# Two units' sums moved from ScalarE to VectorE beside the silu of z, and the first FFN rows split later

## The chip, the cores and the metric

One Trainium2 chip, all 8 of its cores, each with its own quarter of one of two sequences. The metric is device time in microseconds of the slowest core; lower is better.

## The reference

A Mamba block and a feed-forward block with ternary weights, each with a residual and a layer norm behind it. Input: 2 sequences of 4096 tokens of width 512.

```
x, z   = split(h @ in_proj_w.T)                  # 1024 channels each
x      = silu(causal_conv4(x) + conv_b)
dt,B,C = split(x @ x_proj_w.T)                   # 64, 16, 16
dt     = softplus(dt @ dt_proj_w.T + dt_proj_b)
state[t] = exp(dt*A) * state[t-1] + dt*B*x       # 16 states per channel
y      = (sum over states of state*C + x*D) * silu(z)
h1     = layernorm(h + y @ out_proj_w.T)
f      = relu(h1 @ q(W1).T + b1) @ q(W2).T + b2  # q: to -1, 0, 1 by mean(|W|)
out    = layernorm(h1 + f)
```

## The kernel before

Each core first computes the state that the tokens ahead of its own would leave (the first half of the span), then its own 1024 tokens in two chunks of 512, then the FFN in two chunks of 512. All instructions of all engines are written out by hand in order, with semaphores between the engines; tables say at which slot of an engine's queue each extra piece of work stands. The change touches only tables of the last chunk.

**The unit.** A chunk has 64 units: 4 pairs of channel blocks (256 channels) times 16 states. For unit u and its two halves k = 0 and 1:

- ScalarE makes the decay exp(dt*A) of the next unit, u+1, half k (`decay`, line 1090), into one of two PSUM buffers. It may start only when the scan that read this buffer last has ended.
- GpSimd saves the last state of unit u-2 (`save_state`, line 941), then multiplies dt*x by B into one of two buffers (line 1039). The product of unit u waits for the scans of unit u-2, whose buffer it overwrites; a gate (line 900, x times silu(z)) follows it in some units (48 to 51, 54, 55).
- VectorE scans half 0, then half 1 (`scan`, line 1491).
- TensorE transposes the states, four matmuls for each half (`transpose_h`, line 1970), into PSUM. The transposes of unit u wait until the copy of unit u-1 in the same buffer has been read.
- The product with C, half by half: for most units by ScalarE (`scale_by_c`, line 1103, two instructions for each half), whose results TensorE then transposes and sums into y (`sum_over_n`, line 1976); for the units in `LAST_BY_DVE` by VectorE, which multiplies and adds into a buffer of its own (`add_by_c`, line 1506 for the first of a pair of channel blocks, four instructions of line 1512 for a later one), and TensorE has no sum for that unit.

**Slots.** ScalarE and TensorE number slots 2u+k. On ScalarE slot 2u+k is: decay(u+1, k), the product with C of unit u-1, half k, and then whatever the tables put there, the roundings (`SPLIT_HI_AT`) ahead of the silu of z (`LAST_SILU_Z_AT`). VectorE has three points in each unit: 3u ahead of its first scan, 3u+1 between its scans, 3u+2 behind them. Each engine works strictly in this order, so what waits holds up all behind it.

**The silu of z** (`silu_z`, line 1165): a table load, four silus of 128x1024, and a table load back (line 1073).

**The first FFN rows.** In units 42 and on TensorE transposes four blocks of normalised rows (`XT_ROWS_AT`, line 1941); ScalarE rounds each block to a shorter format (`split_hi`, line 1171, tile `xhi`); VectorE subtracts that from the block, which gives the remainder (`split_lo`, line 1563, tiles `xlo` and `xlo_rest`, at `SPLIT_LO_AT`). The FFN's first matmuls (line 2241) use both. Blocks 0 and 2 share one PSUM bank, 1 and 3 another. When the remainders are made, the banks take the halves of the output projection (`HALF_AT`, line 1931, two row blocks of six matmul steps each, 2 matmuls a step), which VectorE adds to the residual ahead of the scans of units 57 and 58 (`half_residual`, line 1533); then come two more blocks (`OPEN_AT`, units 58 to 63). Ahead of unit 48's sum TensorE waits for VectorE's skip (line 1518, x*D), which stands behind unit 51's scans and empties the y banks.

The wait that ties ScalarE's decay to VectorE, and the one that ties the remainder to ScalarE:

```
def decay(c, u, j):
    k = 2 * u + j
    wait(act, scanned, c, SCANS, k - 1)
...
def split_lo(it, k, rows):
    dve.wait_ge(hi_ready, it * KM + k + 1)
```

Of the kernel before, what the change touches and what calls it, by code (L numbers as in the profile page):

```python
# [64 lines left out]
NP = NB // 2  # L65
BY_DVE = (1, 3, 9, 12, 17, 38, 39, 45, 47, 54, 57, 60)
BY_ACT = tuple(u for u in range(UNITS) if u not in BY_DVE)
LAST_BY_DVE = (3, 9, 17, 38, 45, 54, 57)
LAST_BY_ACT = tuple(u for u in range(UNITS) if u not in LAST_BY_DVE)
HALVES = 2 * UNITS  # L70
H_SLOT = [u % 3 for u in range(UNITS - 4)] + [1, 0, 2, 1]
# [59 lines left out]
SILU_Z_AT = 117  # L131


LAST_ADD_AT = {15: 3, 34: 9, 59: 17, 121: 38, 141: 45, 169: 54, 179: 57}
ADD_AT = {8: 1, 15: 3, 34: 9, 43: 12, 59: 17, 121: 38, 124: 39, 141: 45, 146: 47, 169: 54, 179: 57, 185: 60}
CONV_AT = {59: ((0, 1),), 66: ((0, 2),), 67: ((0, 3),), 70: ((1, 1),), 71: ((1, 2),), 73: ((1, 3),), 78: ((2, 1),),
           79: ((2, 2),), 81: ((2, 3),), 84: ((3, 1),), 85: ((3, 2), (3, 3)), 88: ((4, 1),), 90: ((4, 2),),
# [21 lines left out]
             (72, 73, 74, 75), (80, 81, 82, 83))  # L159
TOTAL_AT = 32  # L160
EARLY_PARTS = NB - 2
XT_ROWS_AT = {0: (84,), 1: (85,), 2: (88,), 3: (90,)}
HALF_AT = {2: (96, 97, 98, 100, 108, 109), 3: (101, 102, 103, 104, 110, 111)}
OPEN_AT = {0: (116, 117, 118, 119, 120, 121), 1: (122, 123, 124, 125, 126, 127)}


def last_slots():
    slots = {}
    for kind, table in (("o", dict(enumerate(OUT_AT))), ("total", {0: (TOTAL_AT,)}), ("z", dict(enumerate(LAST_Z_AT))),
                        ("xt", XT_ROWS_AT), ("half", HALF_AT), ("end", OPEN_AT)):  # L170
        for i, ats in table.items():
# [4 lines left out]

LAST_SLOTS = last_slots()
LAST_TAKE_Z = {8: 0, 42: 1, 46: 2, 58: 3, 64: 4, 72: 5, 78: 6, 86: 7}
LAST_SILU_Z_AT = 87
LAST_GATE_AT = {3: (6,), 4: (7,), 48: (0,), 49: (1,), 50: (2,), 51: (3,), 54: (4,), 55: (5,)}  # L180
LAST_SKIP_AT = {7: ((3, 0),), 8: ((3, 1),), 56: ((0, 0),), 57: ((0, 1),), 104: ((1, 0), (1, 1)), 155: ((2, 0), (2, 1))}
LAST_STATS_AT = {35: (0,), 41: (1,), 52: (2,), 58: (3,)}
# [1 line left out]
LAST_NORM_AT = {50: (0,), 51: (1,), 52: (2,), 53: (3,)}  # L184
STORE_X1_AT, LOAD_X_AT, ROWS_AT = 33, 37, 40
HALF_READ_AT = {171: 2, 174: 3}
SPLIT_HI_AT = {86: (0, 1), 91: (2,), 93: (3,)}
SPLIT_LO_AT = {135: (0, 1), 142: (2,), 145: (3,)}
THRESHOLDS_AT = 55
EARLY_BELOW_AT = {107: 0, 113: 4}  # L190
EARLY_QUANTISE_AT = {110: 0, 116: 4}
# [169 lines left out]
def layer(nc, x_pre, mask, x_tm, x_cm, w_in, conv_w, conv_b, w_xp, w_dt, b_dt, a_log, d_skip, w_out, b_rows, x1, w1, b1, w2, b2, out):  # L361
    ctx = ExitStack()
    with ctx:
# [261 lines left out]
        def by_dve(c):  # L625
            return LAST_BY_DVE if c.j == CHUNKS - 1 else BY_DVE

# [443 lines left out]
        def _(act):  # L1071
# [89 lines left out]
            def silu_z(c):  # L1161

                wait_read(act, "z", c, NB - 1)
                for q in range(NP):
                    nc.scalar.activation(z[:, pair(q), :], z[:, pair(q), :], ACT.Silu).then_inc(z_ready, 1)
                load_ln_exp()
# [15 lines left out]
            def norm_apply(p, tb):  # L1182

                wait(act, shift_ready, p, 1, 1)
                nc.scalar.activation(xres[:, tb, :], xres[:, tb, :], ACT.Identity, bias=shift[:, tb:tb + 1],
                                     scale=rstd[:, tb:tb + 1]).then_inc(x1_ready, 1)
# [143 lines left out]
            def chunk(c, is_first, is_last):  # L1330
                p, f = c.near(-1), c.near(1)
                for u in range(UNITS):
                    for k in range(2):
# [37 lines left out]
                        if is_last:  # L1371
                            for k in SPLIT_HI_AT.get(at, ()):
                                if k == 0:
# [5 lines left out]
                        if is_last:  # L1379
                            for tb in LAST_NORM_AT.get(at, ()):  # L1380
                                norm_apply(p, tb)
                        if at == (LAST_SILU_Z_AT if is_last else SILU_Z_AT):
                            silu_z(c)
# [47 lines left out]
        def _(dve):  # L1431
# [128 lines left out]
            def split_lo(it, k, rows):  # L1560

                dve.wait_ge(hi_ready, it * KM + k + 1)
                nc.vector.tensor_tensor(xlo[k], rows[:, :], xhi[:, k, :].bitcast(F32), ALU.subtract).then_inc(lo_ready, 1)
# [22 lines left out]
            def quantise(n):  # L1586

                dve.wait_ge(below_ready, QUANTISE_ORDER.index(n) + 1)
                nc.vector.scalar_tensor_tensor(wq[n][:, :], raw[n][:, :], thr[:, n // KM, 0:1], below[:, :],
                                               ALU.is_gt, ALU.subtract).then_inc(quantised, 1)  # L1590
# [106 lines left out]
            def chunk(c, is_first, is_last):  # L1697
                p, f = c.near(-1), c.near(1)
                def between(at):
                    add_at = LAST_ADD_AT if is_last else ADD_AT  # L1700
                    if at in add_at:
# [29 lines left out]
                    if not is_first:  # L1731
# [12 lines left out]
                        if at in EARLY_QUANTISE_AT:  # L1744
                            quantise(EARLY_QUANTISE_AT[at])
                        for k in SPLIT_LO_AT.get(at, ()):
                            split_lo(0, k, G[LAST_BANK["xt", k]])
# [598 lines left out]
```

## Time and profile before

| | us |
|---|---|
| median of 3 runs | 1528.02 |
| lowest, highest | 1462.28, 1577.01 |
| the profiled execution, its own time | 1462.34 |
| its span on the slowest core (4), first to last instruction | 1460.6 |
| spans of the 8 cores | 1452.2 to 1460.6 |

TensorE (PE) is busy for 1328.7 us of that span, VectorE (DVE) 1236.4, ScalarE (ACT) 1040.4, GpSimd (POOL) 543.5. Times in the rows below are microseconds from the span's start. A row of a timeline gives the start, the time from the first start to the last end, engine, line, operation, tiles and shapes, the count of instructions merged, and in brackets the idle time of the engine ahead of it with what ended it. Instructions of one engine overlap a little, so the next one starts shortly ahead of the recorded end.

### The profile page before, as it was taken

What the parts mean: (1) busy time and instruction counts of PE and PEld (TensorE: products, weight loads), DVE (VectorE), ACT (ScalarE), POOL (GpSimd) and SP (SyncE); (2) the same over time, 40 slices, a digit from 0 to 9 for tenths busy, and PEclk for the clock granted to TensorE, in tenths of its full rate; (3) what the DMA queues carried; (4) which work ended last, traced back from release to release, by engine and by line L of the source; (5) the groups of instructions that cost most, each with busy time, mean ns of one, the idle gap of its engine ahead of it and who ended that gap; (6) DMA issues with size and microseconds to landing.
All of it is one profiled execution on the core that took longest, in us unless ns stands there. A gap on an engine that the chain in (4) does not pass through costs nothing.

```text
span 1460.6 us, 22901 instructions; the slowest of 8 cores (1452.2 to 1460.6 us)
## 1 busy us (share of the span) xinstructions
PE 1328.7 (91%) x8556; PEld 732.3 (50%) x8556; DVE 1236.4 (85%) x1242; ACT 1040.4 (71%) x1684; POOL 543.5 (37%) x486
## 2 busy tenths in 40 slices
PE   7889899999999999999989976999879888689997
PEld 3434334444344444444433345676566665567875
DVE  5687979999989899998997878998889888686654
ACT  3567857978778688786786858889888797771221
POOL 3220211202112122021120258887799798670000
PEclk9969989999999999999999988999989999899999
DMA  5310201111112010110000015333245464110101
GB/s 140 91 43 30 74 15 59 44 52 51 37 37 66 23 59 16 59 51 15 30 1 31 2 56 175 102 116 102 74 136 157 153 196 144 59 44 1 58 15 44
DMA packets 53934, 97.00 MB, mean 66 GB/s; under 512 B 6368, under 2 KB 10592, under 8 KB 53824
## 3 DMA queue, kind: packets, MB, share of 16 engines
q1 hardware_dynamic: 53824, 95.54, 21.2%
q8 instruction: 69, 1.13, 0.3%
q14 instruction: 41, 0.34, 0.1%
HBM read 91.26 MB, written 4.26 MB: 65 GB/s over the span
## 4 chain that ended last, share of the span: by engine, by line
PE 47%; DVE 25%; ACT 9%; issue 9%; POOL 7%; DMA 2%; DVEq 0%; SPq 0%; ACTq 0%; POOLq 0%
DVE pre_p L1641 9%; PE psum L2104 8%; PE psum L2118 8%; PE psum L2036 7%; DVE h L1491 5%; POOL dbu L1039 5%; PE psum L2241 4%; PE psum L2267 4%; PE psum L1970 3%; PE psum L2061 3%; PE psum L1976 2%; DVE pre_x L1602 2%; ACT ch L1103 2%; ACT pre_p L1267 2%; PE psum L1860 2%
## 5 line engine op out<-in xcount | busy, mean ns | idle before, releaser
L1641 DVE TENSOR_TENSOR pre_p<-pre_p,psum 128x2048 f32<-128x2048 f32 x192 | 437.2, 2278 | 65.7 <-ACT pre_p L1267 62.6
L1267 ACT ACTIVATE pre_p<-psum 128x1024 f32<-128x1024 f32 x384 | 372.3, 1024 | 109.0 <-PE psum L2104 107.5
L1491 DVE TENSOR_TENSOR_SCAN h<-psum,carry,dbu 128x512 f32<-128x512 f32 x256 | 316.6, 1270 | 47.9 <-ACT psum L1090 30.5
L1039 POOL TENSOR_TENSOR dbu<-dtx,bb 128x1024 f32<-128x1024 f32 x128 | 304.1, 2376 | 2.2 <-DMA bb<-b_rows 1.8
L2104 PE MATMUL psum<-diag_a,pre_r 32*128 32x512 f32 x1536 | 257.3, 661 | 11.5 <-ACT pre_p L1267 7.6
L1970 PE MATMUL psum<-ident,h 128*128 128x128 f32 x1024 | 163.9, 291 | 56.6 <-ACT ch L1103 32.1
L1090 ACT ACTIVATE psum<-dt,aneg 128x512 f32<-128x512 f32 x256 | 180.7, 708 | 44.2 <-DVE h L1491 41.9
L1103 ACT ACTIVATE ch<-psum,ct 128x256 f32<-128x256 f32 x436 | 185.0, 486 | 36.2 <-PE psum L1970 36.0
L2118 PE MATMUL psum<-pre_p,pre_z 128*32 128x256 f32 x3072 | 193.9, 395 | 15.7 <-DVE pre_p L1641 15.7
L2036 PE MATMUL psum<-pre_xt,win 128*128 128x387 f32 x512 | 188.8, 513 | 13.1 <-DMA pre_xt<-x_pre 5.8
L962 POOL TENSOR_TENSOR pre_e<-pre_e,pre_rounded 128x384 f32<-128x384 f32 x64 | 69.4, 1085 | 352.2 <-ACT pre_e L1259 352.2
L1970 PEld LDWEIGHTS psum<-ident,h 128*128 128x128 f32 x1024 | 126.3, 150 | 118.6 <-issue 47.4
L2118 PEld LDWEIGHTS psum<-pre_p,pre_z 128*32 128x32 f32 x3072 | 92.3, 112 | 131.3 <-issue 51.9
L2036 PEld LDWEIGHTS psum<-pre_xt,win 128*128 128x128 f32 x512 | 95.0, 195 | 112.8 <-issue 42.4
L1602 DVE SCALAR_TENSOR_TENSOR pre_x<-pre_xz,cw,pre_x 128x384 f32<-128x384 f32 x192 | 130.1, 679 | 15.2 <-ACT pre_xz L1199 10.7
L2104 PEld LDWEIGHTS psum<-diag_a,pre_r 32*128 32x128 f32 x1536 | 78.2, 188 | 112.4 <-issue 88.3
L969 POOL TENSOR_TENSOR pre_x<-pre_x,pre_r 128x384 f32<-128x384 f32 x64 | 63.1, 985 | 172.8 <-DVE pre_r L1622 172.8
L1976 PEld LDWEIGHTS psum<-ident,ch 128*128 128x128 f32 x872 | 105.0, 146 | 32.1 <-issue 30.3
L1976 PE MATMUL psum<-ident,ch 128*128 128x128 f32 x872 | 118.4, 281 | 2.5 <-DVE x L1518 2.5
L1860 PE MATMUL psum<-xt,win 128*128 128x512 f32 x192 | 98.7, 615 | 3.1 <-ACT z L1159 2.2
L1406 ACT ACTIVATE hr<-psum,b1c 128x512 f32<-128x512 f32 x32 | 22.1, 689 | 99.6 <-PE psum L2241 99.6
L1193 ACT ACTIVATE pre_x<-psum,cb,cw 128x384 f32<-128x384 f32 x64 | 42.9, 671 | 59.8 <-PE psum L2036 59.8
(140 smaller groups left out, 1591.2 us busy)
## 6 DMA issues: line engine op xcount, KB each, us to landing
bb<-b_rows SPq DMA_DIRECT2D x128, 256.0 KB, 3.7
win<-w_in SPq DMA_DIRECT2D x96, 256.0 KB, 2.6
piece<-w SPq DMA_DIRECT2D x8, 1024.0 KB, 5.9
raw<-w SPq DMA_DIRECT2D x8, 1024.0 KB, 7.0
pre_xt<-x_pre SPq DMA_DIRECT2D x7, 774.0 KB, 5.2
wout<-w_out SPq DMA_DIRECT2D x8, 256.0 KB, 5.8
xres<-x_tm SPq DMA_DIRECT2D x2, 1024.0 KB, 7.1
x<-xres SPq DMA_DIRECT2D x2, 1024.0 KB, 6.2
```

Of the source, the lines that this page charges most:

```text
L1039: nc.gpsimd.tensor_tensor(dbu[:, u % 2, :, :], dtx[:, pair(q), :], bb[:, u % BB_RING:u % BB_RING + 1, :].to_broadcast([P, 2, TC]), ALU.mul ...
L1090: nc.scalar.activation(DA[j][:, :], dt[:, c.par, i, :], ACT.Exp, scale=aneg[:, i, n:n + 1])\
L1103: ins = nc.scalar.activation(ch[:, b % 2, tb, :], HT[k][:, tb % 2, :], ACT.Copy, scale=ct[:, c.par, tb, n:n + 1])
L1267: nc.scalar.activation(to, ARG_HALF[half], ACT.Exp).then_inc(exp_done, 1)
L1491: nc.vector.tensor_tensor_scan(h[:, H_SLOT[u], j, :], DA[j][:, :], dbu[:, u % 2, j, :], carry[:, c.par, n, i:i + 1], ALU.mult, ALU.add).th ...
L1602: nc.vector.scalar_tensor_tensor(x_out, pre_xz[b % XZ_RING][:, back:back + PRE_T], cw[:, i, KC - 1 - back:KC - back], x_out, ALU.mult, ALU ...
L1641: nc.vector.tensor_tensor(weights, weights, dtx_t.unsqueeze(2).broadcast_to([P, 4, NS, ROWS]), ALU.mult)\
L1970: ins = nc.tensor.transpose(HT[k][:, tb % 2, j * P:(j + 1) * P], h[:, H_SLOT[u], j, tb * P:(tb + 1) * P], ident[:, :])
L1976: return nc.tensor.matmul(Y[j][:, tb * P:(tb + 1) * P], src, ident[:, :], start=begins and tb == 0, stop=False, is_transpose=True, skip_gr ...
L2036: ins = nc.tensor.matmul(bank[:, 0:PRE_T + HALO], win[:, b % 2, k, :], pre_xt[m % 2][:, k, :], start=(k == 0), stop=(k == KM - 1))
L2104: ins = nc.tensor.matmul(ARG[part][:, :], pre_r[m % 2][rows, i, blk * P:(blk + 1) * P], diag_a[rows, i, :, :].rearrange("p n c -> p (n c)" ...
L2118: ins = nc.tensor.matmul(ACC[n % 4 * ROWS:(n % 4 + 1) * ROWS, 0:2 * P], pre_z[:, b % 2, n, column:column + ROWS], pre_p[:, slot:slot + 2, ...
```

## The change

In the last chunk VectorE makes the product with C of units 43 and 44 and no longer that of unit 45, which goes to ScalarE. The silu of z moves by one slot, behind the first decay of unit 45. The transposes of the four row blocks, their roundings and their remainders move to later slots, each rounding to one of its own, all behind the silu. The output halves move to later slots by one to four.

```
-LAST_BY_DVE = (3, 9, 17, 38, 45, 54, 57)
+LAST_BY_DVE = (3, 9, 17, 38, 43, 44, 54, 57)
-LAST_ADD_AT = {15: 3, 34: 9, 59: 17, 121: 38, 141: 45, 169: 54, 179: 57}
+LAST_ADD_AT = {15: 3, 34: 9, 59: 17, 121: 38, 134: 43, 136: 44, 169: 54, 179: 57}
-XT_ROWS_AT = {0: (84,), 1: (85,), 2: (88,), 3: (90,)}
-HALF_AT = {2: (96, 97, 98, 100, 108, 109), 3: (101, 102, 103, 104, 110, 111)}
+XT_ROWS_AT = {0: (88,), 1: (90,), 2: (94,), 3: (96,)}
+HALF_AT = {2: (99, 100, 101, 103, 110, 111), 3: (104, 105, 106, 107, 112, 113)}
-LAST_SILU_Z_AT = 87
+LAST_SILU_Z_AT = 88
-SPLIT_HI_AT = {86: (0, 1), 91: (2,), 93: (3,)}
-SPLIT_LO_AT = {135: (0, 1), 142: (2,), 145: (3,)}
+SPLIT_HI_AT = {91: (0,), 93: (1,), 96: (2,), 98: (3,)}
+SPLIT_LO_AT = {138: (0,), 140: (1,), 145: (2,), 148: (3,)}
```

## Rows read from the trace of the kernel before

**Rows 1.** The page: TensorE's busy time, share of the span, instructions.

```profile
PE 1328.7 (91%) x8556; PEld 732.3 (50%) x8556; DVE 1236.4 (85%) x1242; ACT 1040.4 (71%) x1684; POOL 543.5 (37%) x486
```

**Rows 2.** Windows, end of the last chunk: stretch, length, busy by engine, granted clock, DMA.

```profile
1225.00:1250.00 25.00, 16.92 (x97) 13.15 (x96) 14.79 (x14) 21.95 (x40) 12.52 (x12) 0.77 0.20 64
1250.00:1275.00 25.00, 19.45 (x114) 15.94 (x113) 19.89 (x21) 17.57 (x38) 22.26 (x18) 0.85 0.21 63
1275.00:1300.00 25.00, 20.24 (x133) 14.99 (x132) 22.17 (x23) 18.14 (x38) 21.12 (x18) 1.00 0.23 75
1300.00:1325.00 25.00, 25.00 (x143) 17.96 (x142) 12.62 (x12) 14.54 (x32) 7.56 (x6) 1.00 0.00 1
1325.00:1450.00 125.00, 124.20 (x526) 96.77 (x525) 76.20 (x118) 26.84 (x43) 0.00 (x0) 1.00 0.07 26
```

**Rows 3.** ScalarE's timeline around the silu of z.

```profile
1237.22 0.61 ACT L1171 ACTIVATE xhi<-psum 128x512 fp32r<-128x512 f32 x1
...
1238.58 0.69 ACT L1090 ACTIVATE psum<-dt,aneg 128x512 f32<-128x512 f32 x1
1239.20 0.83 ACT L1103 ACTIVATE ch<-psum,ct 128x256 f32<-128x256 f32 x2
1240.05 1.28 ACT L1165 ACT_TABLE_LOAD   x1
1241.34 3.90 ACT L1165 ACTIVATE z<-z 128x1024 f32<-128x1024 f32 x4
1245.25 1.28 ACT L1073 ACT_TABLE_LOAD   x1
1246.55 0.69 ACT L1090 ACTIVATE psum<-dt,aneg 128x512 f32<-128x512 f32 x1
```

**Rows 4.** VectorE's timeline, units 44 to 59.

```profile
1239.30 1.28 DVE L1491 TENSOR_TENSOR_SCAN h<-psum,carry,dbu 128x512 f32<-128x512 f32 x1 [2.51 <-ACT psum L1090]
...
1247.44 2.46 DVE L1491 TENSOR_TENSOR_SCAN h<-psum,carry,dbu 128x512 f32<-128x512 f32 x2 [5.67 <-ACT psum L1090]
...
1255.48 1.27 DVE L1491 TENSOR_TENSOR_SCAN h<-psum,carry,dbu 128x512 f32<-128x512 f32 x1
1256.67 0.66 DVE L1563 TENSOR_TENSOR xlo_rest<-psum,xhi 128x512 fp32r<-128x512 f32 x1
...
1260.20 3.62 DVE L1491 TENSOR_TENSOR_SCAN h<-psum,carry,dbu 128x512 f32<-128x512 f32 x3
...
1268.63 2.46 DVE L1491 TENSOR_TENSOR_SCAN h<-psum,carry,dbu 128x512 f32<-128x512 f32 x2 [1.24 <-POOL dbu L1039]
...
1290.28 0.66 DVE L1533 TENSOR_TENSOR xres<-psum,xres 128x512 f32<-128x512 f32 x1
...
1298.52 1.63 DVE L1512 SCALAR_TENSOR_TENSOR ya<-psum,ct,ya 128x256 f32<-128x256 f32 x4
```

**Rows 5.** GpSimd's timeline: save of unit 47, product of unit 49, gate.

```profile
1258.60 0.19 POOL L941 TENSOR_TENSOR carry<-h,ones_pair 128x2 f32<-128x2 f32 x1 [2.20 <-DVE h L1491]
1258.75 2.37 POOL L1039 TENSOR_TENSOR dbu<-dtx,bb 128x1024 f32<-128x1024 f32 x1
1261.07 1.28 POOL L900 TENSOR_TENSOR x<-x,z 128x512 f32<-128x512 f32 x1
```

**Rows 6.** TensorE's timeline, unit 44 to the FFN's first matmul.

```profile
1248.14 1.09 PE L1970 MATMUL psum<-ident,h 128*128 128x128 f32 x4 [6.53 <-ACT ch L1103]
...
1271.87 1.22 PE L1976 MATMUL psum<-ident,ch 128*128 128x128 f32 x8 [2.53 <-DVE x L1518]
...
1288.71 0.63 PE L1970 MATMUL psum<-ident,h 128*128 128x128 f32 x4 [0.82 <-DVE ya L1506]
...
1290.48 1.02 PE L1931 MATMUL psum<-wout,x 128*128 128x512 f32 x2
...
1299.52 0.63 PE L1970 MATMUL psum<-ident,h 128*128 128x128 f32 x4 [2.98 <-DVE ya L1512]
...
1321.15 0.48 PE L2241 MATMUL psum<-xhi,wq 128*128 128x512 f32 x1
```

## The prediction

> **What bounds the kernel now.** I read the page's busy times first: TensorE is busy for 91% of the span [rows 1], so a change counts by what it does to TensorE's time and gaps. Then the windows over the end of the last chunk [rows 2]: between 1225 and 1275 TensorE is busy 16.92 and 19.45 of 25 us, at a granted clock of 0.77 and 0.85; between 1300 and 1325 it is busy all 25.00, and in the FFN after it 124.20 of 125, both at clock 1.00. The edits lie between 1235 and 1293, in the loose part, and what they are worth is how far they move the start of the tight part. TensorE's rows show that start: the transpose of unit 58 at 1299.52, which had waited 2.98 for VectorE's sum of unit 57; from there to the FFN's first matmul at 1321.15 it has no gap [rows 6]. Next I read the timelines of ScalarE, VectorE and GpSimd backwards from there. The chain is: the silu block (two table loads with four silus between them, 1240.05 to 1246.55) [rows 3], behind which VectorE sat idle for 5.67 [rows 4]; units 45 to 47 on VectorE; from the end of unit 47's scans GpSimd, whose save, product and gate take about 3.7 per unit [rows 5]; VectorE's skip, for which TensorE waited 2.53 at 1271.87 [rows 6]; and the sum of unit 54, which releases TensorE at 1288.71.
>
> I write T(u) for the transposes of unit u, D(u,k) for its decays, C(u,k) for ScalarE's product with C. Times are those of the profiled execution; of 1462.34 us, 1460.6 are the span. I use 0.03 to 0.20 for a hand-over between engines (D(44,1) ends at 1239.27 and its scan starts at 1239.30; D(45,0) ends at 1247.24 and its scan starts at 1247.44) [rows 3, 4].
>
> **Step 1, ScalarE up to the silu.** Two roundings leave slot 86: they and the wait between them took 1237.22 to 1238.58. D(44,1) follows the take of z directly, at 1237.22 instead of 1238.58; C(42,1) at 1237.84; D(45,0), with no product of unit 43 behind it, comes ahead of the silu, from 1238.57 to 1239.26. The table load starts at 1239.27 instead of 1240.05. The block takes 6.50, so D(45,1) runs from 1245.77 to 1246.46. The rows show each load at 1.28 with the next instruction 0.01 to 0.02 behind it [rows 3], and I go by that. The Trainium skill (ScalarE: Activation LUTs, What ACT_TABLE_LOAD costs) has a drain of some 1.38 us beside each load of 1.28; if such drains appeared only now, two of them would put 2.76 on everything below, 1468.5 in all; the trace before shows none.
>
> **Step 2, VectorE beside the silu.** The second scan of unit 44 starts at 1237.94 instead of 1239.30, and VectorE is free at 1239.14. The sum of a unit is four instructions, 1.63 (line 1512) [rows 4]. Unit 43's is done by 1240.75, the first scan of unit 45 by 1242.0, unit 44's sum by 1243.6. T(43) and T(44), on which they wait, need C(42,1) (done 1238.7) and unit 43's sum, so they are there in time. VectorE then idles 2.9 for D(45,1); the second scan of unit 45 starts at 1246.49 where it stood at 1248.64 (one scan, 1.20, behind 1247.44). The 3.2 us of added sums cost nothing: the silu hides them, and without that cover each would cost 1.63. The sum of unit 45, which stood between units 46 and 47, goes. So far: 2.15 earlier.
>
> **Step 3, roundings 0 and 1.** The remainder of row block 0 now stands ahead of unit 46's first scan and needs its rounding, which is queued on ScalarE behind D(46,1), and that waits for the second scan of unit 45 (it overwrites that scan's buffer), which ends at 1247.77. D(46,1) to 1248.51, rounding (0.61) to 1249.05, remainder (0.66) [rows 4], scan at 1249.67. Block 1's remainder, behind unit 46's scans (end 1252.1), waits for D(47,1), C(45,1) and its rounding: 0.7, 0.8, 0.5, to 1254.28, so unit 47 begins at 1254.89 instead of 1255.48. No remainder lies between its two scans any more; they end at 1257.35, and before at 1258.52 (GpSimd's save at 1258.60) [rows 5]. So far: 1.17 earlier.
>
> **Step 4, roundings 2 and 3: the loss.** Remainder 2 now stands between the two scans of unit 48, and its rounding on ScalarE stands at slot 96, behind D(49,0), which waits for the first of these very scans. A full round trip stands inside the unit: first scan ends 1258.57; ScalarE is still in C(46,1), so D(49,0) runs 1258.93 to 1259.62, C(47,0) to 1260.38, rounding to 1260.87; remainder to 1261.57; second scan 1261.48 to 1262.76, where it ended at 1261.47 before. Queued behind the waiting remainder are that scan, and so D(50,1) and GpSimd's next save. Unit 49 has the same with remainder 3 and slot 98: first scan 1262.68 to 1263.96, D(50,0) to 1264.85, C(48,0) to 1265.60, rounding to 1266.10, remainder to 1266.80, second scan 1266.71 to 1267.97. Before, it ended at 1263.82 (three scans from 1260.20, 3.62 in all). So 4.15 later.
>
> **Step 5, GpSimd absorbs half.** Before, VectorE waited 1.24 ahead of unit 51 for GpSimd's product [rows 4], so not all of the 4.15 arrives there. After, GpSimd's save of unit 49 waits for 1267.97: save 0.15 (1258.60 to 1258.75), product 2.37 [rows 5], hand-overs 0.2; unit 51 starts at 1270.70 instead of 1268.63. 2.07 later.
>
> **Step 6, carried on.** The skip follows unit 51 and TensorE already waited for it, so T(50) is 2.07 late; it releases C(50,0), D(52,1), unit 52's scan, and then GpSimd's products to unit 56 with two gates among them, which were back to back before. Unit 54's sum and T(55) follow 2.07 late, at 1290.78 instead of 1288.71. The output halves moved (a pair takes 1.02 at most [rows 6]) add two in unit 53 and take two from unit 54; T(54) then ends at 1289.1, ahead of the sum at 1289.97, so they hide.
>
> **Step 7, the first half's residual.** VectorE adds it ahead of unit 57's scans, before at 1290.28, 1.57 behind the start of T(55) [rows 4, 6]. Its last part moves from slot 109, long past, to 111: behind both transposes of unit 55, the part that stood at 1290.48 and takes 1.02. It ends 2.79 behind the start of T(55), so VectorE waits till 2.85 instead of 1.57: 1.28 more. The second half ends 5.39 behind that start, ahead of its residual (5.83), and hides.
>
> **The sum.** 2.07 + 1.28 = 3.35 at unit 58, from which TensorE's queue is as it was. 1462.34 + 3.35 = 1465.7. Hand-overs of 0.1 either way in some ten places give 1463.5 to 1468. The three runs shown lie at 1462.28, 1528.02 and 1577.01; the profiled execution is at the lowest, 65.7 under the median, and no row here says which of them a later time will resemble. That spread is put into the upper end of the range (1465.7 + 65.7 = 1531.4) and into nothing else.
>
> **Rivals.** *Not slower: GpSimd's chain covers the round trips* (0.15). Its place is units 48 and 49, and it decides if the second scan of unit 49 ends before GpSimd is ready for its save: 1257.57 + 2 x 3.7 = 1265.0. Then the gain of step 3 lives on, 1.17 earlier at unit 55; with step 7 the time is 1462.4, without it 1461.2. For it: the wait of 1.24 ahead of unit 51, which is slack of just this kind [rows 4]. Against: step 4 has 1267.97, three too late. *More than my sum: TensorE's clock* (0.2). After the idle 6.53 ahead of 1248.14 a group of four transposes took 1.09 [rows 6] where 0.63 stands later, and the clock of that window and the next is 0.77 and 0.85 [rows 2], which means stretches at 1.2 instead of 2.4 GHz. The round trips leave TensorE gaps of 2 to 3 us in units 47 to 49, and one of about 3 ahead of the skip. If the slow level then holds at 1273.9, the sum of unit 48 costs 0.9 more, T(50) 0.45, and each pair of halves behind it 0.7: 1.3 to 3.5, 1467 to 1469.2. For it: the two low windows. Against: the gap of 2.53 ahead of 1271.87 left the clock at 1.00 from 1275 [rows 2, 6]. The Trainium skill (TensorE: Matmul & The Clock Gate, A second HAM failure mode) says that frequent short idling between groups of matmuls makes the clock go back and forth; these gaps are of that kind, and the chance is set by the rows. *The sums are not hidden* (0.05): if T(43) or T(44) came late, 1.6 to 3.3 more, part of it lost in GpSimd's waits. The forecast itself has 0.6.
>
> **Numbers.** Forecast 1465.7, its own range 1463.5 to 1468; with the rivals and the spread of the runs 1460.5 to 1532. A measurement of this kernel can tell about 2% from no change, some 29 us, and no case above comes near that: faster 0.03, same 0.94, slower 0.03.
>
> **What would show it.** Right: D(45,0) ahead of the table load; VectorE's gap behind the silu near 2.9; two new idle times of some 2.3 ahead of the remainders in units 48 and 49; the skip some 2 us later; a wait ahead of the first half's residual; TensorE unbroken from unit 58. Wrong: remainders without a wait ahead of them, the second scan of unit 49 before 1265, or the FFN's first matmul before 1321.

## The result and the profile after

The changed kernel takes 1471.02 us (median of 14 runs), the kernel before 1463.94 in the same rounds; the ratio is 1.0057, 95% interval 1.0036 to 1.0078, so some 5 to 11 us slower, and inside the 2% that count as the same. 3.35 us (1.0023) were forecast. Some executions run slowed in some cores, whatever the kernel, so the ratio is of the others alone, and the rows of after are those of core 4 (span 1463.2), as two other cores of the profiled execution were slowed.

Timeline of VectorE after, units 44 to 57 (it answers to [rows 4]):

```profile
1234.33 1.28 DVE L1491 TENSOR_TENSOR_SCAN h<-psum,carry,dbu 128x512 f32<-128x512 f32 x1 [1.17 <-ACT psum L1090]
1235.53 1.63 DVE L1512 SCALAR_TENSOR_TENSOR ya<-psum,ct,ya 128x256 f32<-128x256 f32 x4
1237.08 1.27 DVE L1491 TENSOR_TENSOR_SCAN h<-psum,carry,dbu 128x512 f32<-128x512 f32 x1
1238.27 1.63 DVE L1512 SCALAR_TENSOR_TENSOR ya<-psum,ct,ya 128x256 f32<-128x256 f32 x4
1242.88 1.28 DVE L1491 TENSOR_TENSOR_SCAN h<-psum,carry,dbu 128x512 f32<-128x512 f32 x1 [2.98 <-ACT psum L1090]
1245.44 0.69 DVE L1563 TENSOR_TENSOR xlo<-psum,xhi 128x512 fp32r<-128x512 f32 x1 [1.27 <-ACT xhi L1171]
...
1250.66 0.69 DVE L1563 TENSOR_TENSOR xlo<-psum,xhi 128x512 fp32r<-128x512 f32 x1 [2.17 <-ACT xhi L1171]
...
1257.29 0.69 DVE L1563 TENSOR_TENSOR xlo_rest<-psum,xhi 128x512 fp32r<-128x512 f32 x1 [2.39 <-ACT xhi L1171]
...
1262.51 0.69 DVE L1563 TENSOR_TENSOR xlo_rest<-psum,xhi 128x512 fp32r<-128x512 f32 x1 [2.17 <-ACT xhi L1171]
...
1267.11 2.46 DVE L1491 TENSOR_TENSOR_SCAN h<-psum,carry,dbu 128x512 f32<-128x512 f32 x2 [0.37 <-POOL dbu L1039]
...
1291.15 0.69 DVE L1533 TENSOR_TENSOR xres<-psum,xres 128x512 f32<-128x512 f32 x1 [1.25 <-PE psum L1931]
```

The two sums lie beside the silu and the idle time behind it falls from 5.67 to 2.98. Then each of the four remainders stands behind an idle time that ScalarE's rounding ends: 1.27, 2.17, 2.39, 2.17. Ahead of unit 51 VectorE waits 0.37 for GpSimd where it waited 1.24, and GpSimd by then waits for VectorE's scans (1.48 ahead of its save of unit 49): the slack that hid part of the delay is used up. The first half's residual waits 1.25 for TensorE.

ScalarE after, at the silu (it answers to [rows 3]): the decay of unit 45 stands ahead of the table load, and no drain shows around the loads.

```profile
1234.91 0.72 ACT L1090 ACTIVATE psum<-dt,aneg 128x512 f32<-128x512 f32 x1
1235.65 1.28 ACT L1165 ACT_TABLE_LOAD   x1
1236.94 3.90 ACT L1165 ACTIVATE z<-z 128x1024 f32<-128x1024 f32 x4
1240.86 1.28 ACT L1073 ACT_TABLE_LOAD   x1
1242.16 1.30 ACT L1090 ACTIVATE psum<-dt,aneg 128x512 f32<-128x512 f32 x2
```

TensorE after, from the sum of unit 48 to the FFN (it answers to [rows 6]):

```profile
1270.35 1.72 PE L1976 MATMUL psum<-ident,ch 128*128 128x128 f32 x8 [2.90 <-DVE x L1518]
1271.86 1.06 PE L1970 MATMUL psum<-ident,h 128*128 128x128 f32 x4
1272.71 1.67 PE L1931 MATMUL psum<-wout,x 128*128 128x512 f32 x2
1274.22 0.60 PE L1970 MATMUL psum<-ident,h 128*128 128x128 f32 x4
...
1300.41 0.63 PE L1970 MATMUL psum<-ident,h 128*128 128x128 f32 x4 [2.98 <-DVE ya L1512]
1300.88 1.47 PE L1931 MATMUL psum<-wout,x 128*128 128x512 f32 x2
1302.14 1.06 PE L1970 MATMUL psum<-ident,h 128*128 128x128 f32 x4
1303.00 1.89 PE L1931 MATMUL psum<-wout,x 128*128 128x512 f32 x2
1304.70 0.62 PE L1970 MATMUL psum<-ident,h 128*128 128x128 f32 x4
...
1323.73 0.48 PE L2241 MATMUL psum<-xhi,wq 128*128 128x512 f32 x1
```

Here is what the forecast's sum did not have. Behind the wait of 2.90 the transposes of unit 50 take 1.06 and a pair of the output halves 1.67; behind the wait of 2.98 ahead of unit 58 pairs take 1.47 and 1.89. At the full clock the same groups take 0.60 and 1.02. The window of 1250 to 1275, as in [rows 2], and the windows over the two places, after:

```profile
1250.00:1275.00 25.00, 17.12 (x90) 13.68 (x90) 17.01 (x17) 14.79 (x33) 18.43 (x15) 0.79 0.22 54
1269.50:1275.00 5.50, 4.65 (x19) 3.49 (x20) 3.11 (x5) 1.56 (x4) 3.62 (x3) 0.69 0.25 66
1275.00:1300.00 25.00, 21.26 (x132) 15.24 (x130) 20.85 (x21) 17.92 (x37) 20.24 (x18) 1.00 0.33 73
1300.00:1306.00 6.00, 5.59 (x18) 3.10 (x19) 3.81 (x6) 3.53 (x8) 2.40 (x3) 0.72 0.01 3
1306.00:1325.00 19.00, 19.00 (x117) 14.01 (x116) 8.69 (x8) 10.49 (x24) 5.28 (x4) 1.00 0.00 1
```

The granted clock is 0.69 and 0.72 at the two places, in part the level of 1.2 GHz. Before, the same two places had it at 1.00:

```profile
1271.00:1276.50 5.50, 4.63 (x29) 3.42 (x30) 3.87 (x5) 2.76 (x6) 3.69 (x4) 1.00 0.25 85
1299.00:1305.00 6.00, 5.48 (x27) 3.40 (x28) 4.67 (x6) 4.38 (x10) 3.27 (x3) 1.00 0.01 3
```

To compare kernels I count from the start of unit 43's second scan, which lies ahead of all edits, to later rows of the same core, and take the median of the eight cores. (Core 4 before: FFN's first matmul 1321.15 less 1234.00 is 87.15.) These differences agree within 0.3 us or so between cores, unless the clock falls in one core and not in another; the spans within a run differ mostly by 5 to 12 us, through the part ahead of unit 43 that nothing here touches.

| kernel | 47 ends | 49 ends | 51 starts | 52 ends | 57 starts | T(58) | FFN | time to before, 95% |
|---|---|---|---|---|---|---|---|---|
| before | 24.52 | 29.82 | 34.63 | 42.37 | 56.85 | 65.51 | 87.14 | |
| changed | 23.34 | 34.02 | 36.74 | 45.35 | 61.43 | 70.09 | 93.41 | 1.0057 (1.0036 to 1.0078) |
| sums_only | 20.91 | 26.48 | 31.41 | 40.28 | 55.70 | 64.36 | 87.57 | 1.0010 (0.9978 to 1.0043) |
| splits_only | 26.14 | 36.81 | 39.52 | 47.80 | 64.33 | 72.99 | 94.65 | 1.0053 (1.0034 to 1.0072) |
| lo_later | 19.09 | 25.73 | 30.08 | 38.89 | 54.76 | 63.43 | 86.74 | 0.9986 (0.9964 to 1.0007) |
| two_lo_later | 23.34 | 29.12 | 33.47 | 42.26 | 58.18 | 66.84 | 90.15 | one run, 1467.81 us |
| half_back | 23.34 | 34.02 | 36.73 | 45.34 | 60.13 | 70.30 | 93.62 | 1.0028 (1.0005 to 1.0052) |
| pe_filled | 23.34 | 36.02 | 38.74 | 46.48 | 62.27 | 70.84 | 92.50 | 1.0022 (1.0000 to 1.0045) |
| two_fills | 23.34 | 34.03 | 36.75 | 44.49 | 60.33 | 68.90 | 90.56 | 1.0022 (1.0010 to 1.0035) |
| sums_filled | 20.91 | 26.48 | 31.41 | 39.15 | 53.64 | 62.21 | 83.87 | 0.9978 (0.9967 to 0.9988) |
| sums_skip | 20.91 | 26.47 | 31.41 | 37.56 | 52.07 | 61.27 | 84.38 | 0.9971 (0.9956 to 0.9986) |
| skip_fill | 20.91 | 26.48 | 31.41 | 37.56 | 52.06 | 61.17 | 82.83 | 0.9989 (0.9962 to 1.0016) |

The stretch grows by 6.27, inside the interval of the whole time's loss (5.3 to 11.4). From the FFN's first matmul to the end both kernels take 139.5.

### The profile page after: what moved, and what is told of

It reads as the page before. It is cut to its first block, busy times and chain, and to the rows that moved or that the text cites. A ratio compares the mean times of both kernels' runs of the same rounds, so it can differ in the third digit from the quotient of the medians.

```text
span 1493.9 us, 22886 instructions; the slowest of 8 cores (1462.6 to 1493.9 us)
## 1 busy us (share of the span) xinstructions
PE 1356.8 (91%) x8548; PEld 738.9 (49%) x8548; DVE 1236.9 (83%) x1246; ACT 1039.6 (70%) x1680; POOL 542.5 (36%) x486
## 4 chain that ended last, share of the span: by engine, by line
PE 52%; DVE 23%; ACT 9%; issue 8%; POOL 5%; DMA 2%; DVEq 0%; SPq 0%; ACTq 0%; POOLq 0%
PE psum L2104 9%; PE psum L2118 9%; DVE pre_p L1641 8%; PE psum L2036 7%; DVE h L1491 5%; POOL dbu L1039 4%; PE psum L2241 4%; PE psum L2267 4%; PE psum L1970 3%; DVE pre_x L1602 3%; PE psum L2061 3%; PE psum L1976 2%; PE psum L2050 2%; PE psum L1860 2%; ACT ch L1103 2%
## 5 line engine op out<-in xcount | busy, mean ns | idle before, releaser
L2104 PE MATMUL psum<-diag_a,pre_r 32*128 32x512 f32 x1536 | 261.5, 676 | 12.4 <-ACT pre_p L1267 12.4
L2118 PE MATMUL psum<-pre_p,pre_z 128*32 128x256 f32 x3072 | 203.9, 410 | 14.6 <-DVE pre_p L1641 14.6
```

The lines of the kernel that those rows point to most:

```text
L2104: ins = nc.tensor.matmul(ARG[part][:, :], pre_r[m % 2][rows, i, blk * P:(blk + 1) * P], diag_a[rows, i, :, :].rearrange("p n c -> p (n c)" ...
L2118: ins = nc.tensor.matmul(ACC[n % 4 * ROWS:(n % 4 + 1) * ROWS, 0:2 * P], pre_z[:, b % 2, n, column:column + ROWS], pre_p[:, slot:slot + 2, ...
```

## The experiments

**The two parts alone.** sums_only is the kernel before with `LAST_BY_DVE`, `LAST_ADD_AT` and the silu's slot 88 from the change; splits_only is the changed kernel with these three back:

```
-LAST_BY_DVE = (3, 9, 17, 38, 43, 44, 54, 57)
+LAST_BY_DVE = (3, 9, 17, 38, 45, 54, 57)
-LAST_ADD_AT = {15: 3, 34: 9, 59: 17, 121: 38, 134: 43, 136: 44, 169: 54, 179: 57}
+LAST_ADD_AT = {15: 3, 34: 9, 59: 17, 121: 38, 141: 45, 169: 54, 179: 57}
-LAST_SILU_Z_AT = 88
+LAST_SILU_Z_AT = 87
```

> The kernel before with only the sums of units 43 and 44 on VectorE, that of 45 on ScalarE, and the silu of z one slot later; transposes, roundings, remainders and halves at their old slots. Theory (the sums are free beside the silu and the later splits are the whole loss): unit 47's scans end some 3.5 earlier against unit 43 than before (21 instead of 24.5), unit 51 some 3 earlier, the stretch to the FFN 84 to 85 instead of 87.1, time 0.997 to 0.999 of before. Rival (the added sums hold up VectorE or TensorE): the stretch is 87 or longer, time 1.0 or more.

> The changed kernel with the sums back (45 on VectorE, 43 and 44 on ScalarE) and the silu back at slot 87; transposes, roundings, remainders and halves at their new slots. Theory (the later splits are the loss, the sums a gain of some 3): from unit 43's second scan to the FFN's first matmul 93 to 97 us, unit 49's scans end at 36 to 38 instead of 34.0 in the changed kernel, time 1.005 to 1.008 of before. Rival (sums and splits only lose together): the stretch is 88 or shorter, time 1.0 to 1.001.

With the sums alone unit 51 starts 3.22 earlier than before, with the later splits alone 4.89 later, with both 2.11 later. So the theory of each part holds at unit 51. But the sums alone give nothing at the FFN (87.57): there the theory was wrong, and the rival's number came (87 or longer) without its mechanism, as the sums hold up nothing ahead of unit 51. The table and the rows of sums_only say where the gain went. Of the 3.22, 1.15 are left at unit 57, and behind T(58) another 1.5 go (23.1 to the FFN, before 21.63), though the wait ahead of it is 2.98 as before. The first loss lies in the window from 1269 to 1276, which has a clock of 0.57,

```profile
1269.00:1276.00 7.00, 6.76 (x24) 4.93 (x25) 3.23 (x4) 2.79 (x6) 3.86 (x5) 0.57 0.28 78
```

behind a wait of TensorE that has grown from 2.53 to 4.21:

```profile
1264.43 0.60 PE L1970 MATMUL psum<-ident,h 128*128 128x128 f32 x4
1269.24 1.94 PE L1976 MATMUL psum<-ident,ch 128*128 128x128 f32 x8 [4.21 <-DVE x L1518]
1270.97 1.06 PE L1970 MATMUL psum<-ident,h 128*128 128x128 f32 x4
```

**The round trips.** lo_later moves all four remainders one unit on, two_lo_later only blocks 2 and 3; all else as changed.

```
-SPLIT_LO_AT = {138: (0,), 140: (1,), 145: (2,), 148: (3,)}
+SPLIT_LO_AT = {141: (0,), 144: (1,), 148: (2,), 151: (3,)}   # lo_later
+SPLIT_LO_AT = {138: (0,), 140: (1,), 148: (2,), 151: (3,)}   # two_lo_later
```

> The changed kernel with the four remainders one unit later (points 141, 144, 148, 151), everything else as changed. Measure: from the start of unit 43's second scan to the FFN's first matmul, 87.1 us in the kernel before and 93.4 in the changed one on an undisturbed core. Theory (the remainders wait a round trip behind roundings that stand behind decays of the same unit): no wait ahead of a remainder, unit 51 starts some 6 us earlier against unit 43 than in the changed kernel (30 instead of 36.7), the stretch is 84 to 87, time 0.995 to 1.0 of before. Rival (the added sums and the moved halves cost it, the remainders only wait where VectorE would wait anyway): unit 51 less than 1.5 earlier than in the changed kernel, stretch 92 to 93.4, time 1.004 to 1.007.

> The changed kernel with only remainders 2 and 3 one unit later (points 148 and 151); 0 and 1 stay at 138 and 140. Theory (the loss is the round trip inside units 48 and 49; GpSimd's chain from the end of unit 47 keeps the earlier gain without it): unit 47's scans end at 23.3 as in the changed kernel, unit 49's at 29 to 29.5 instead of 34.0, unit 51 starts at 33.4 to 33.8, against 34.63 before and 36.74 in the changed kernel. Rival (GpSimd is the bound there whatever VectorE does): unit 51 at 36 to 36.7.

lo_later: no remainder waits any more (on core 4 each follows a scan directly, with 0.67 of its own and no idle time ahead of it, as here), and unit 51 starts at 30.08, 6.66 earlier than in the changed kernel.

```profile
1253.70 0.67 DVE L1563 TENSOR_TENSOR xlo_rest<-psum,xhi 128x512 fp32r<-128x512 f32 x1
```

two_lo_later: unit 47 ends as in the changed kernel, unit 49 at 29.12 instead of 34.02, unit 51 starts at 33.47. That is 1.16 ahead of before, the gain of unit 47 handed on whole by GpSimd, which VectorE now waits for in each unit:

```profile
1259.04 1.28 DVE L1491 TENSOR_TENSOR_SCAN h<-psum,carry,dbu 128x512 f32<-128x512 f32 x1 [0.38 <-POOL dbu L1039]
1260.23 0.67 DVE L1563 TENSOR_TENSOR xlo_rest<-psum,xhi 128x512 fp32r<-128x512 f32 x1
1260.82 1.27 DVE L1491 TENSOR_TENSOR_SCAN h<-psum,carry,dbu 128x512 f32<-128x512 f32 x1
1262.77 1.28 DVE L1491 TENSOR_TENSOR_SCAN h<-psum,carry,dbu 128x512 f32<-128x512 f32 x1 [0.68 <-POOL dbu L1039]
```

So the round trips of units 48 and 49 cost 3.27 at unit 51, those of 46 and 47 another 3.39. Of lo_later's 4.55 ahead of before only 0.40 is left at the FFN: 1.36 goes in the halves (below), the rest (1.1 from unit 51 to 56, 1.7 behind T(58)) behind TensorE's waits.

**The halves.** half_back puts the last two parts of the first half back.

```
-HALF_AT = {2: (99, 100, 101, 103, 110, 111),
+HALF_AT = {2: (99, 100, 101, 103, 108, 109),
```

> The changed kernel with the last two parts of the first output half back at slots 108 and 109 (from 110 and 111). Theory (VectorE's residual of the first half waits 1.28 for slot 111): that wait goes, from unit 56's first scan to unit 57's falls from 5.5 to 4.2, the stretch from unit 43 to the FFN from 93.4 to some 92.1, time 1.005 of before. Rival (TensorE is late there anyhow, so that the two parts cost elsewhere what they save): the stretch stays at 93.0 to 93.8.

The rival holds. The first residual no longer waits (unit 56 to 57: 4.16), but the second now does, and the stretch is 93.62. TensorE's queue has two pairs more in unit 54, so that the transposes of unit 55 come behind it and with them the second half:

```profile
1295.28 0.67 DVE L1533 TENSOR_TENSOR xres<-psum,xres 128x512 f32<-128x512 f32 x1
1295.86 1.27 DVE L1491 TENSOR_TENSOR_SCAN h<-psum,carry,dbu 128x512 f32<-128x512 f32 x1
1297.29 1.28 DVE L1491 TENSOR_TENSOR_SCAN h<-psum,carry,dbu 128x512 f32<-128x512 f32 x1 [0.17 <-ACT psum L1090]
1299.72 0.69 DVE L1533 TENSOR_TENSOR xres<-psum,xres 128x512 f32<-128x512 f32 x1 [1.14 <-PE psum L1931]
```

**TensorE's gaps.** These kernels have extra transposes of the identity, whose results nobody reads, in banks that are free at that time. pe_filled has 14 in each of six gaps, two_fills 20 ahead of the sum of unit 48 and 18 ahead of unit 58, both on the changed kernel.

```
# two_fills, indentation cut; in sum_over_n:
+if c.j == CHUNKS - 1 and u == 48:
+    pe.wait_ge(lo_ready, KM)
+    for m in range(FILL_48):                   # 20
+        nc.tensor.transpose(G[LAST_BANK["half", 3]][:, 0:P], ident[:, :], ident[:, :])
# in transpose_h:
+if c.j == CHUNKS - 1 and u == 58 and k == 0:
+    pe.wait_ge(half_read, 1)
+    for n in range(FILL_58):                   # 18
+        nc.tensor.transpose(G[LAST_BANK["end", 0]][:, 0:P], ident[:, :], ident[:, :])
```

> The changed kernel with 14 extra transposes of the identity into a bank that is free at that time, in each of TensorE's gaps: ahead of units 45, 47, 48, 49, ahead of the sum of unit 48 and ahead of unit 58. No dependence is changed but that TensorE is busy there. Theory (2.85 of the 6.2 us lost between unit 43 and the FFN are matmuls at the lower granted clock after these gaps): the transposes of unit 50 take 0.60 instead of 1.06, the first ones of unit 58 are followed by pairs of 1.02 instead of 1.47 and 1.89, the stretch falls from 93.4 to 90.5 or 91, time 1.003 of before. Rival (the moved halves make TensorE late, whatever its clock): the stretch stays at 93 or grows.

> The changed kernel with extra transposes of the identity in two of TensorE's gaps alone, into banks that are free: 20 ahead of the sum of unit 48 (gap 2.90) and 18 ahead of unit 58 (gap 2.98). Theory (2.8 of the loss are matmuls at the lower granted clock behind these two gaps): unit 51 as in the changed kernel at 36.7, from there to the end of unit 52's scans 7.7 instead of 8.6, from the transposes of unit 58 to the FFN 21.6 instead of 23.3, stretch 90.5, and no stretch at 0.5 behind unit 50. Rival (the low stretches come of the gaps in units 45 to 49, which stay): the times stay at 8.6 and 23.3, stretch 93.4.

pe_filled shows the effect unclearly: from unit 58 to the FFN it takes 21.66, but the fills ahead of units 47 to 49 themselves run at the low clock (14 in 3.24) and hold up unit 48, so that unit 51 starts 2.0 later than in the changed kernel; the stretch is 92.50, and the theory's 90.5 or 91 is missed. two_fills shows it cleanly. All is as changed to unit 51, then 7.74 to the end of unit 52 (8.61 in the changed kernel, 7.74 before), 21.66 behind T(58) (23.32, before 21.63), 90.56 in all, where the theory had 90.5. The rows, and the windows behind the two places, with the granted clock at 1.00:

```profile
1270.09 2.35 PE L1993 MATMUL psum<-ident 128*128 128x128 f32 x20
1273.08 1.31 PE L1981 MATMUL psum<-ident,ch 128*128 128x128 f32 x8 [0.64 <-DVE x L1519]
1274.22 0.60 PE L1975 MATMUL psum<-ident,h 128*128 128x128 f32 x4
...
1299.02 2.13 PE L1968 MATMUL psum<-ident 128*128 128x128 f32 x18
1302.07 0.66 PE L1975 MATMUL psum<-ident,h 128*128 128x128 f32 x4 [0.93 <-DVE ya L1513]
1302.56 1.02 PE L1932 MATMUL psum<-wout,x 128*128 128x512 f32 x2
1303.42 0.60 PE L1975 MATMUL psum<-ident,h 128*128 128x128 f32 x4
```

```profile
1272.00:1278.00 6.00, 5.36 (x36) 3.84 (x34) 4.19 (x5) 2.76 (x6) 4.14 (x4) 1.00 0.27 86
1302.00:1308.00 6.00, 5.93 (x31) 3.82 (x32) 4.73 (x7) 4.80 (x11) 3.35 (x3) 1.00 0.00 0
```

38 matmuls of no use make the stretch 2.85 shorter. What is left over before, 3.42, is close to what the forecast's two terms add up to (3.35).

**Better than both.** sums_filled has sums_only's edits and fills at the same two places (32 and 18 transposes). sums_skip has sums_only's edits and VectorE's skip one unit earlier, so that TensorE's own work starts sooner and the first gap closes; skip_fill adds the 18 ahead of unit 58.

```
-LAST_SKIP_AT = {..., 155: ((2, 0), (2, 1))}
+LAST_SKIP_AT = {..., 152: ((2, 0), (2, 1))}
```

> The kernel with the sums and the silu moved and nothing else, with 32 extra transposes of the identity ahead of the sum of unit 48 (gap 4.21 there) and 18 ahead of unit 58. Theory (the sums gain 3.2 at unit 51, and the lower clock behind two of TensorE's gaps takes 3.7 back): stretch from unit 43 to the FFN 84.0 instead of 87.6, time 0.998 of before. Rival (what takes the gain back is TensorE's own queue, with more work behind unit 50): stretch 87 to 88.

> The kernel with the sums and the silu moved and nothing else, and VectorE's skip of the third pair of channel blocks behind unit 50 instead of 51 (point 152 instead of 155), so that TensorE's gap ahead of the sum of unit 48 is filled with its own work. Theory: the gap of 4.21 falls to 1 or 2, no low clock behind it, unit 51 stays at 31.4, unit 52's scans end at 37 to 38 instead of 40.3, stretch from unit 43 to the FFN 82.4 to 84.5, time 0.997 of before, faster than both kernels. Rival (the skip holds up unit 51 and GpSimd with it, or another gap opens in TensorE): unit 51 at 32.7, stretch 86 to 88, time 1.0.

> The sums and the silu moved, the skip behind unit 50, and 18 extra transposes of the identity ahead of unit 58 (gap 2.57 there). Theory (the last stretch of lower clock costs 1.5 of the 23.1 us between the transposes of unit 58 and the FFN): that stretch takes 21.6, the one from unit 43 to the FFN 82.7 to 83.0 instead of 84.4, time 0.996 of before. Rival (another gap takes the low clock over): 84 to 84.5, time 0.997.

sums_filled comes to 83.87: the sums' gain of 3.2 arrives at the FFN once the clock stays up. In sums_skip TensorE waits 0.52 instead of 4.21 ahead of the sum of unit 48:

```profile
1260.35 1.22 PE L1976 MATMUL psum<-ident,ch 128*128 128x128 f32 x8 [0.52 <-DVE x L1518]
```

Unit 51 is not late, unit 52 ends 2.72 earlier than in sums_only, and the stretch is 84.38, although in six of the eight cores the clock still falls ahead of the FFN (23.1 behind T(58) in the median; 21.63 in the other two). Both times lie below that of either kernel, 2 to 6 us under before by their intervals, though inside the 2% that count as the same. skip_fill has the shortest stretch (82.83, 21.66 of it behind T(58), as expected), but its time, 0.9989 with an interval across 1 where 0.996 was expected, is not told apart from before or from sums_skip's.

## Why the prediction was wrong

**Steps 1 to 5 came as worked out.** Forecast against measured change at each point: end of unit 47, 1.17 earlier against 1.18; end of unit 49, 4.15 later against 4.20; start of unit 51, 2.07 later against 2.11. The added sums are hidden by the silu: alone they gain at unit 51, and unit 43's and 44's 1.63 stand inside what was idle. The remainders wait one round trip each, and two_lo_later and lo_later take the cost away by moving the remainders alone. The rival "not slower: GpSimd's chain covers the round trips" is out by its own mark (1265.0, which is 7.65 behind the end of unit 47's scans): unit 49 ended 10.68 behind unit 47, and 5.78 in two_lo_later, where the chain does carry the gain.

**Step 7 was right in size and incomplete in cause.** 1.28 forecast, 1.36 measured, and the wait stands where it was put. That it comes of the parts' slots alone is not so: with the parts back the second half takes its place, since TensorE has the same work to do in the same units.

**Step 6 and the sum failed, by one term that both lacked.** Step 6 said "carried on", 2.07 from unit 51 to the sum of unit 54; the runs show 2.11 at unit 51 and 3.22 at unit 56. The sum said "from which TensorE's queue is as it was": the queue is, but takes 23.32 instead of 21.63. Together 2.8 of the 6.27 that the stretch grew by were priced at nothing, and two_fills gives them back (2.85) with no table changed. They are matmuls at the lower clock behind two waits of TensorE. The rival on the clock had the mechanism, its first place (the skip) and a fair size (1.3 to 3.5 above the sum; 2.9 came), but a chance of 0.2, because the wait of 2.53 before had left the clock up. One such wait was too little to go by: the wait here is longer (2.90), and TensorE was busy 17.12 of 25 us in the window there, where it was 19.45 before. Neither difference is shown to be the reason. Ahead of unit 58, the place that the rival did not name, the wait is 2.98 in both kernels. With this term missing, 1471.0 lies above the forecast's own range (1463.5 to 1468); that it is inside the wide one (1460.5 to 1532) is luck of the spread of the runs that was put into its upper end.

Idle TensorE time, then clock 0.69 and 0.72, and time given back when the wait is filled: the Trainium skill (TensorE: Matmul & The Clock Gate, HAM oscillation — how this bites in real kernels) describes waits of the matmul stream that let the clock fall, so that the next burst starts slow, and these rows agree. The drain that the Trainium skill (ScalarE: Activation LUTs, What ACT_TABLE_LOAD costs) puts beside each table load is not in these rows either: each load takes 1.28 and its successor starts 0.01 to 0.02 behind it, and the rows decide.

**What stays open.** That filling a wait keeps the clock up is shown; which unfilled wait lowers it isn't settled. The wait ahead of unit 58 is 2.98 before, after and in sums_only, which has before's transposes and halves. Before, all cores keep the full clock behind it; after, all eight lose 1.7, and in sums_only all eight lose 1.3 or more. Nor does less work ahead of the wait explain it: in the 20 us ahead of it TensorE is busy 18.2 before and 18.8 after (core 4). In sums_skip a wait of only 2.57 costs six cores 1.4 to 1.7 and two cores nothing. In splits_only three cores of eight lose 1.7 and five do not, behind the same 2.98. Core 4:

```profile
1303.55 0.63 PE L1970 MATMUL psum<-ident,h 128*128 128x128 f32 x4 [2.98 <-DVE ya L1512]
1304.02 1.47 PE L1931 MATMUL psum<-wout,x 128*128 128x512 f32 x2
```

and core 6 of the same execution:

```profile
1305.71 0.63 PE L1970 MATMUL psum<-ident,h 128*128 128x128 f32 x4 [2.99 <-DVE ya L1512]
1306.18 1.02 PE L1931 MATMUL psum<-wout,x 128*128 128x512 f32 x2
```

## What to carry to other kernels

Where two engines work in strict order, look at what the producer has queued ahead of the awaited instruction: if that waits for the consumer's own last step, each use costs a round trip, here a wait of 1.3 to 2.4 us, and one unit of distance removes it. Time gained upstream of TensorE is kept only if TensorE's wait doesn't grow in its place: sums_only gained 3.2 us at unit 51 and lost them all to the clock, 2.1 behind a wait that had grown from 2.53 to 4.21 and 1.5 behind one that was as long as before. Close such a wait by releasing TensorE's own work earlier, as the skip does here, or fill it: the matmuls of no use did as well (83.87 with both waits filled, 84.38 with the skip).

## What the hardware showed unexpectedly

Waits of TensorE of some 3 us ahead of a stretch that it bounds cost 1.1 and 1.7 us in matmuls at 1.2 GHz, and 18 to 20 idle transposes in the wait (2.1 to 2.4 us of TensorE's time) take the cost away in all eight cores. The same wait, in the same place, cost 1.7 in three cores and nothing in five (splits_only), and one of 2.57 cost some 1.5 in six cores (sums_skip) where 2.98 had cost nothing in eight (before): the length of the wait alone does not tell.
